# Last stage of a graph transformer: results one batch later, types loaded among the head's products

## The diff under test

Results of batch `b - 2` instead of `b - 1` are made in the turn of batch `b`; the sums (`added`) exist twice, and moments and roots four times. On TensorE the types of batch `b + 2` are read into registers between the products of the head of batch `b`, one read behind each product, and `outputs` uses the registers. The first two batches read their types as before.

```diff
-        halves = [big_arena.take([BT, 6]) for _ in range(3)]
-        moments = [big_arena.take([BT, 2]) for _ in range(3)]
-        roots = [big_arena.take([BT]) for _ in range(3)]
+        halves = [big_arena.take([BT, 6]) for _ in range(4)]
+        moments = [big_arena.take([BT, 2]) for _ in range(4)]
+        roots = [big_arena.take([BT]) for _ in range(4)]
...
-        added = big_arena.take([BT, HID])
+        added = [big_arena.take([BT, HID]) for _ in range(2)]
...
-            def outputs(l, b, typed_before=0):
+            def outputs(l, b, typed_before=0, types=None):
...
                 for j in range(BT):
+                    w = types[j] if types else ds(type_of(b, j), 1)
                     mm = pe.matmul(bank(3, P, j * HID, (j + 1) * HID), agg_t[:, j * P:(j + 1) * P],
-                                   weights[:, ds(type_of(b, j), 1), 3, :].rearrange("p o d -> p (o d)"), start=True, stop=True)
+                                   weights[:, w, 3, :].rearrange("p o d -> p (o d)"), start=True, stop=True)
...
# TensorE, head_stage
+                types = None
                 for b in range(NBATCH):
                     if b + 1 < NBATCH:
-                        outputs(o, b + 1)
+                        outputs(o, b + 1, 0, types)
+                    types = []
...
                     for j in range(BT):
                         mm = pe.matmul(bank(4 + b % 2, P, j * HID, (j + 1) * HID), head_t[:, j * P:(j + 1) * P], head_w, start=True, stop=True)
+                        if b + 2 < NBATCH:
+                            types.append(ds(type_of(b + 2, j), 1))
                     mm.then_inc(s_hy, 1)
...
# ScalarE
             def result_rooted(b):
+                k = 1 + 2 * (b % 2)
                 act.wait_ge(s_var2, b + 1)
-                act.activation(roots[1], moments[1][:, :, 1], ACT.Sqrt, bias=eps_col[:, 0:1]).then_inc(s_sd2, 1)
+                act.activation(roots[k], moments[k][:, :, 1], ACT.Sqrt, bias=eps_col[:, 0:1]).then_inc(s_sd2, 1)
...
# VectorE, inputs_added
-                    if b > 0:
-                        dve.wait_ge(s_res, b)
+                    if b > 1:
+                        dve.wait_ge(s_res, b - 1)
...
-                    measured(1, added, s_var2)
+                    measured(k + 1, added[b % 2], s_var2)
...
# VectorE, head_stage
-                    if b > 0:
-                        results(b - 1)
+                    if b > 1:
+                        results(b - 2)
                 inputs_added(NBATCH - 1)
+                results(NBATCH - 2)
                 results(NBATCH - 1)
```

More of the change, by code:

```diff
@@ L1590, in inputs_added @@
                     deviations(k, s_sd, o * NBATCH + b)
-                    if b > 0:
-                        dve.wait_ge(s_res, b)
+                    if b > 1:
+                        dve.wait_ge(s_res, b - 1)
                     for j in range(BT):
-                        ins = dve.scalar_tensor_tensor(out=added[:, j, :], in0=ps[:, 4 + b % 2, j * HID:(j + 1) * HID], scalar=roots[k][:, j:j + 1],
+                        ins = dve.scalar_tensor_tensor(out=added[b % 2][:, j, :], in0=ps[:, 4 + b % 2, j * HID:(j + 1) * HID], scalar=roots[k][:, j:j + 1],
                                                        in1=x_again[:, b * BT + j, :], op0=ALU.mult, op1=ALU.add)
@@ L1603, in results @@
                     dve.wait_ge(s_var2, b + 1)
-                    deviations(1, s_sd2, b)
+                    k = 1 + 2 * (b % 2)
+                    deviations(k, s_sd2, b)
                     for j in range(BT):
-                        ins = dve.tensor_scalar(result[b % RESULTS][:, j, :], added[:, j, :], moments[1][:, j, 0:1], roots[1][:, j:j + 1],
+                        ins = dve.tensor_scalar(result[b % RESULTS][:, j, :], added[b % 2][:, j, :], moments[k][:, j, 0:1], roots[k][:, j:j + 1],
                                                 ALU.subtract, ALU.mult)
```

## The program it belongs to

```python
agg = segment_sum(alpha[..., None] * m, dst)          # per node, 128 wide
out = silu(typed_linear(agg, ntype, Wa))              # weights by node type, 8 types
al = sigmoid(skip[ntype])[:, None]
out = out * al + x * (1.0 - al)
emb = (out - mu) / sqrt(var + EPS) * g + b
y = emb @ Wff + bff
...
x = layernorm(x + y)                                  # the kernel's output
```

## Baseline

| what | us |
| --- | --- |
| time, median of three runs | 2575.22 |
| the profiled execution: its time | 2576.82 |
| its span | 2575.0 |
| start of `outputs` of batches 2 to 7 (L816) | 2489.96, 2499.67, 2509.30, 2518.92, 2528.70, 2538.35 |
| VectorE, from the first blend of batch 7 to the last moments of batch 6's sums (L1575 to L1491) | 2548.12 to 2553.12 |
| VectorE, `results` of batch 4 with its reciprocal (L1496, L1606) | 2537.21 to 2538.53 |
| VectorE idle ahead of the results of batch 4 and of batch 5 | 2.20 and 3.43 |
| GpSimd idle ahead of the first store of batches 4 and 5 | 4.87 and 4.68 |

### Its profile

One profiled execution on the slowest core, in us unless ns is written; L12 is line 12 of the kernel. 1 busy time (PEld: TensorE's weight loads), 2 busy tenths in 40 slices (PEclk: granted clock), 3 DMA queues, 4 the chain that ended last, 5 costly groups with the idle time before them and its releaser, 6 DMA issues.

```text
span 2575.0 us, 45080 instructions
## 1 busy us (share of the span) xinstructions
PE 1619.9 (63%) x9429; PEld 1386.4 (54%) x9429; DVE 1635.8 (64%) x4076; ACT 963.6 (37%) x1604; POOL 1794.8 (70%) x1865
## 2 busy tenths in 40 slices
PE   1553566766666666766577276776666666667654
PEld 0442556655655555656455265665565555556543
DVE  6334566767666666767445476676766666767645
ACT  0332333434343333334255243343333433434333
POOL 4645777777777777777444677777777777777654
PEclk9986676667677776667689577666666777766655
DMA  5855888888888888888255688888888888888640
GB/s 144 237 214 191 245 243 242 252 241 250 238 244 246 251 241 248 239 245 234 77 184 210 192 257 239 243 255 241 248 242 245 250 245 245 246 236 253 186 90 22
DMA packets 622798, 569.86 MB, mean 221 GB/s; under 512 B 92846, under 2 KB 548862, under 8 KB 616199
## 3 DMA queue, kind: packets, MB, share of 16 engines
q0 software_dynamic: 91520, 269.32, 35.0%
q1 hardware_dynamic: 274962, 165.48, 22.5%
q10 hardware_dynamic: 256064, 132.72, 17.8%
HBM read 390.90 MB, written 191.20 MB: 226 GB/s over the span
## 4 chain that ended last, share of the span: by engine, by line
POOL 49%; issue 21%; PE 14%; DMA 7%; DVE 5%; ACT 2%; SPq 2%; POOLq 1%; ACTq 0%; DVEq 0%
POOL big L730 46%; PE ps L1001 5%; DMA big<-line_table,slot_idx 4%; PE ps L865 2%; PE ps L843 2%; PE ps L816 1%; POOL x_slots L675 1%; DVE big L1458 1%; DVE big L1639 1%; PE ps L793 1%; DVE big L1685 1%; PE ps L955 1%; PE ps L851 0%; SPq L599 0%; POOL line_table L681 0%
## 5 line engine op out<-in xcount | busy, mean ns | idle before, releaser
L730 POOL DMA_INDIRECT big<-line_table,slot_idx x1568 | 1509.0, 962 | 495.9 <-issue 467.5
L1001 PE MATMUL ps<-big 128*128 128x136 f32 x3136 | 609.9, 379 | 307.6 <-DVE big L1685 260.5
L1001 PEld LDWEIGHTS ps<-big 128*128 128x128 f32 x3136 | 592.0, 283 | 331.7 <-issue 331.7
L955 PE MATMUL ps<-big,small 128*128 128x128 f32 x3136 | 571.6, 340 | 122.2 <-DMA big<-q_table 71.8
L955 PEld LDWEIGHTS ps<-big,small 128*128 128x128 f32 x3136 | 498.2, 242 | 144.0 <-issue 111.7
L1639 DVE TENSOR_TENSOR big<-big,ps 128x512 f32<-128x512 f32 x392 | 267.7, 683 | 446.8 <-DMA big<-line_table,slot_idx 408.5
L1229 ACT ACTIVATE small<-ps 128x408 f32<-128x408 f32 x588 | 264.7, 471 | 686.6 <-PE ps L1001 648.1
L1641 DVE TENSOR_REDUCE small<-big 128x32 f32<-128x512 f32 x392 | 269.0, 686 | 13.5
L1185 ACT ACTIVATE small<-small,part_minus 128x1024 f32<-128x1024 bf16 x196 | 223.7, 1141 | 112.9 <-ACT small L1215 62.8
L1630 DVE TENSOR_TENSOR big<-iota_row,cols 128x512 f32<-128x512 f32 x392 | 246.1, 690 | 0.1
L1685 DVE TENSOR_TENSOR big<-big,ps 128x512 f32<-128x512 f32 x392 | 242.2, 680 | 6.0 <-ACT small L1209 6.0
(11 more groups left out here) (223 smaller groups left out, 1586.5 us busy)
## 6 DMA issues: line engine op xcount, KB each, us to landing
big<-q_table SPq DMA_DIRECT2D x1274, 64.0 KB
row_table<-small ACTq DMA_DIRECT2D x196, 408.0 KB
small<-rel_rows SPq DMA_DIRECT2D x98, 512.0 KB
row_table<-small ACTq DMA_DIRECT2D x98, 272.0 KB
big<-line_table,slot_idx POOLq DMA_INDIRECT x1568
big<-q_table ACTq DMA_DIRECT2D x294, 64.0 KB
small<-reset_rows SPq DMA_DIRECT2D x196, 64.0 KB
small<-small SPq DMA_DIRECT2D x196, 8.5 KB
```

The lines of the kernel that those rows point to most:

```text
L730: pool.indirect_dma_start(out=lines[:, e.b, t, :], out_offset=None, in_=line_table, in_offset=bass.IndirectOffsetOnAxis(ap=slot_idx[e.b][: ...
L955: mm = pe.matmul(bank(j % 2, P, t % QT * P, (t % QT + 1) * P), spread[:, t, :], window[e.u][:, t, :], start=True, stop=True)
L1001: mm = pe.matmul(bank(2 + (UNITS * e.r + unit) % BANKS, P, at, at + SUMS), hot[e.u][:, t, :], lines[:, e.b, t, AT_SUMS:LINE], start=True, ...
```

## Measured

Change in run time: -0.22%.

The kernel takes 2570.32 us after the change (median of ten runs, 2567.51 to 2574.55) against 2575.75 us before (ten runs, 2572.52 to 2578.36); the ratio is 0.9978, with a 95% interval of 0.9968 to 0.9987, so between 3 and 8 us less. The profiled execution has a span of 2569.8 us, before 2575.0.

A forecast was written before the change was run, and what follows sets the result against it. The prediction took a ScalarE-TensorE loop to bound the last stage, with GpSimd's stores bounding its tail: 6.6 us from shorter turns minus 1.1 us of tail, 5.5 us less, gives 2569.7 us, range 2566.3 to 2573.5.

The forecast's parts named there:

- The mechanism: Last stage: type reads sit inside a ScalarE-TensorE loop, once per batch; moving them cuts a turn from 9.62 to about 8.5 us.
- VectorE stands outside the loop: Last stage: VectorE idles about 2 us a turn for the roots; moving results one batch back only removes that idle time.
- What the typed products save: Last stage, TensorE: reads taken out of the typed products save 0.76 + 1.06 = 1.8 us a turn.
- What the reads cost in their new place: Head's products, TensorE: four reads hold up the transposes to near 4.9 us instead of 4.3, giving back some 0.7 us.
- The tail: After the last Silu: GpSimd's twelve stores at 1.29 us end 22.0 us later, against 20.9 before; gives back 1.1 us.
- The sum: Whole kernel: last Silu 6.6 us earlier minus 1.1 us of longer tail, 5.5 us less, 2569.7 us.
- The rival of the forecast: Head's products: reads cost as much as they save, the turn stays at 9.6 us, only the longer tail remains: 2576.3 us.

## Looking back

### Why the prediction was right

The forecast was 2569.7 us, a gain of 5.5 us; measured were 2570.32 us and a gain of 5.4 us (ratio 0.9978, interval 0.9968 to 0.9987). The stage that was changed became 6.75 us shorter in the trace. The mechanism was right; of the terms, two were mis-sized (what the reads cost in their new place, and the tail), which did not show in the sum.

- **The main cause.** The gain is the reading of the node types, taken out of a loop between ScalarE and TensorE that turns once for each batch. A turn went from 9.62 to 8.22 us, at the same granted clock (0.50). With the reads moved alone and the results left where they were the kernel took 2569.72 us, ratio 0.9977 to before, the same as the whole change; with the results moved alone it took 2578.5 us, ratio 1.0007 (0.9996 to 1.0017).
- **VectorE stands outside the loop.** This was the forecast, and its 2 us of idle time a turn were said to be worth nothing. It holds for the long turn: with the results moved alone the turns stayed at 9.62 to 9.69 us. It was incomplete for the short turn: with the reads moved alone VectorE's division of the sums ended too late in every second turn (8.9 us, against 8.0 to 8.1), in the mean 0.14 us a turn more than with both parts. The results made one batch later take this away; the prediction did not see it. It is worth 0.7 us in all, and that is net: the long turns lost 1.4 us, and in the short ones the granted clock was 0.71 instead of 0.50, which gave about half of it back.
- **What the typed products save** (the products by the weights of a tile's type) was put at 1.8 us a turn: 1.06 us of reads between them and 0.76 us of the first read ahead of them. Measured: 1.07 us (3.14 to 2.07) and 0.66 us (0.81 to 0.15 between the end of the copy and their start). They do not start 0.05 us after the copy, as the head's products do; 0.10 us remains.
- **What the reads cost in their new place** was put at 0.7 us a turn, by a cost of 0.77 us a read wherever it stands. This term was mis-sized: the distance between reads fell from 0.80 to 0.67 us, the transposes of the sums ended 4.5 us into the turn and not near 4.9, and ScalarE started its copy of the sums at 4.51 us instead of 4.21 us: 0.3 us. With no read in the turn at all it was 7.90 us at the same clock, 0.3 us less than the 8.22. So the turn was 8.22 to 8.37 us instead of the forecast 8.5, and the last Silu came 8.0 us earlier after the start of the turns, not 6.6.
- **The tail** (from the last Silu to the last store) was to be 1.1 us longer, as three batches of results reach GpSimd late and its twelve stores take 1.29 us each. It was 1.30 us longer (20.91 to 22.21 us), with the results moved alone too, and 20.91 us again with the reads moved alone. The first of the twelve stores was put 6.4 us after the Silu and came 7.04 us after it, since it begins 0.79 us after VectorE's results and not 0.1; the twelve then took 15.17 us, not 15.5. GpSimd's last store began 9.3 us after the last result was ready.
- **The sum** does not follow from its own terms: 0.8 us in the first turn and five times 1.1 us are 6.3 us, where 6.6 was used. It came out right for the measured median partly by luck: the stage gained 1.2 us more than forecast, and in the profiled execution 1.5 us of it were not seen in the span, since the stage began that much later. Over all runs the difference between 6.75 and the 5.4 us measured lies inside the interval (3 to 8 us), and no run here tells it from chance.

The rival of the forecast, reads that cost as much in the new place as they save, would have left the turn at 9.6 us. No turn of the changed kernel is near it.

### What to carry to other kernels

A register read between matmuls holds TensorE's in-order queue for 0.65 to 0.80 us here (0.65 where 24 reads stand with nothing between them), and what it costs depends on what the queue would have done meanwhile: price it by the slack at its place, not by its length. At clock 0.50 four reads cost 1.7 us a turn between the typed products (9.62 us, against 7.90 with no read in the turn) and 0.3 us between the head's (8.22). Placed behind the transposes of the sums, directly ahead of the typed products, they cost nothing where TensorE could start them before the transposes (7.90 us), but where the transposes waited for VectorE the reads waited with them, and the turn was 8.67 us. A place that is free only while another engine is early is not safe: look at the turns in which that engine is late. Work that is put off by a batch must be paid for at the end: look which engine drains the last batches before moving results later.

### What the runs showed of the hardware

- TensorE's sequencer can execute the register reads that stand behind matmuls while those matmuls have not begun in the array: with the reads behind the transposes of the sums, the first read started 0.7 us before the transposes ahead of it. Where those transposes had to wait for VectorE, it did not: in one such turn reads and transposes began together, at 2517.0 us, and the typed products started 0.93 us after ScalarE's copy instead of 0.15.
- The granted clock of TensorE differs between kernels that do the same matmuls. In the kernels before and after, five of the six full turns were at 0.50 (1.2 GHz) throughout, and one had 0.68 and 0.70 in the mean. With the results moved alone two of six were at 0.68, with the reads moved alone three at 0.71. With all types read ahead three turns were at 0.68, 0.78 and 1.00 (2.4 GHz), and with the reads behind the transposes three at 0.99, 1.00 and 0.96:

```profile
2492.93:2499.49 6.56, 3.19 (x24) 2.72 (x24) 4.22 (x21) 4.72 (x7) 5.04 (x6) 0.99 0.29 53
2499.49:2506.37 6.88, 3.40 (x24) 2.74 (x24) 6.64 (x35) 4.73 (x7) 3.67 (x4) 1.00 0.49 40
2506.37:2514.09 7.72, 3.60 (x24) 2.78 (x24) 7.44 (x38) 4.73 (x7) 4.07 (x4) 0.96 0.11 34
2514.09:2522.76 8.67, 6.12 (x24) 5.03 (x24) 8.32 (x42) 4.73 (x8) 5.04 (x5) 0.50 0.12 34
2522.76:2530.66 7.90, 5.85 (x24) 5.05 (x24) 7.62 (x41) 4.72 (x8) 4.19 (x5) 0.50 0.09 26
```

  At the higher clock a turn is up to 1.34 us shorter (6.56 against 7.90). Whether denser products bring the higher clock or these executions only met it is open: there is one trace of each kernel, and in this one the higher clock came first and the lower after it. VectorE has some 7.6 us of work a turn and then falls behind: in the third of these turns (7.72 us) TensorE waited 1.27 us for its division of the sums. What made that turn long, though, are the reads that waited with the transposes: the typed products started 1.11 us after ScalarE's copy. With all types read ahead the transposes waited for VectorE too, 0.63 us in one turn, and the typed products still started 0.15 us after the copy.
- ScalarE loads a table twice a turn, 1.28 us each, for Silu and for the root, 2.56 of the 7.9 us of a turn without reads. The Trainium skill ("ScalarE: Activation LUTs", section "What ACT_TABLE_LOAD costs") has 1283 ns for the load and 1380 ns of drain with it. The first agrees; the second does not show here, where after the last Silu (2537.82 to 2538.42) the root's table load begins 0.02 us later, at 2538.44, and the root itself 0.01 us behind the load.
